# Attention outputs divided by feature, and a new order of units and slots, in an adaLN block

## What was changed

- Outputs: the values' tile is filled with ones and 16 of each 32 columns are overwritten, so the weighing steps give each row sum 16 times, below the 16 features of its head. The copied output is not turned. Eight transfers for each half group put features and sums into two tiles with the features of all heads on partitions. For each pair of groups and half, VectorE takes the reciprocal of 128 x 512 sums and multiplies; the result is the operand of the output product. The turns of outputs and heads are gone.
- Order: attention of group 0 starts after 12 of its 20 slots; slots 18 and 19 of a group stand at the start of its own units, and units stand further ahead of weighing steps.
- The gate and second modulation products move from the last group to the opening; VectorE's work on them is spread over groups 1 to 3.
- Opening: the late weights are loaded after the first group's stacks; projections, rotations and the fourth quad of tokens are cut into pieces between slots; GpSimd adds the rotated queries of quads 2 and 3.

```diff
-OPENING = slots(0, *range(6)) + [("rows", 0, 0)] + slots(0, *range(6, NSLOTS))
+LEAD = 12
+OPENING = slots(0, *range(6)) + [("rows", 0, 0), ("input", 0, 3)] + slots(0, *range(6, 12)) + [("columns", 0, 0), ("gates", 0, 0)]
...
+            def spread(n, half):
+                b, c, first = n // KV_HEADS, n % KV_HEADS // 2, n % 2 * 64
+                cols = slice(half * HALF, (half + 1) * HALF)
...
+                if n >= KV_HEADS:
+                    sp.wait_ge(divided, 2 * c + half + 1)
+                sp.wait_ge(o_copied, n * 2 + half + 1)
+                for head in range(GROUP):
+                    rows = slice(first + HD * head, first + HD * (head + 1))
+                    sp.dma_start(sums[rows, c, cols], o_t[32 * head + HD:32 * head + 2 * HD, half, :]
+                                 ).then_inc(spread_in[half], 16)
+                    sp.dma_start(o_now_t[rows, b, c, cols], o_t[32 * head:32 * head + HD, half, :]
+                                 ).then_inc(spread_in[half], 16)
...
+            sp.dma_start(wmod_sb[:, :, 2 * D:6 * D], mod_rows[:, :, 2 * D:6 * D]).then_inc(in_late, 16)
...
+                if n > 0:
+                    spread(n - 1, 1)
+                spread(n, 0)
                 if n + 1 < NG:
                     move_rows(n + 1, 0)
+            spread(NG - 1, 1)
...
-            def turn_out(n, half, bank):
-                pe.wait_ge(o_copied, n * 2 + half + 1)
-                for t in range(4):
-                    mm = nc.tensor.transpose(bank[:, t * P:(t + 1) * P], o_t[:, half, t * P:(t + 1) * P], ident_sb[:])
-                mm.then_inc(o_turned, 1)
...
+            def second_half(n):
+                pair(n, 18)
+                slots_of(n + 1, 10, 11)
+                pair(n, 20)
+                weigh(n, 3)
...
+            def attend_first(n):
+                pair(n, 0)
+                slots_of(n, 12, 13)
+                pair(n, 2)
+                slots_of(n, 14)
...
             def attend(n):
-                if n > 0:
-                    weigh(n - 1, 7)
+                slots_of(n, 18, 19)
                 pair(n, 0)
+                pair(n, 2)
                 slots_of(n + 1, 0, 1)
...
+            ring_event(("columns", 0, 0))
+            ring_event(("gates", 0, 0))
             pe.wait_ge(rope_read, 3 * QUADS)
-            pe.wait_ge(v_read, QUADS)
-            for n in range(NG - 1):
+            attend_first(0)
+            for n in range(1, NG - 1):
                 attend(n)
             attend_last(NG - 1)
...
-            all_pieces(turn_heads, 2, DC)
-            all_pieces(turn_heads, 3, DC)
             all_pieces(output, 2, 4)
             all_pieces(output, 3, 4)
...
-            nc.gpsimd.memset(v_all[:, :, :, HD:HD + 1], 1.0).then_inc(v_ones, 1)
+            nc.gpsimd.memset(v_all[:], 1.0).then_inc(v_ones, 1)
...
-            def normalise(n, half):
...
+            def divide(n, half):
+                b, c = n // KV_HEADS, n % KV_HEADS // 2
+                cols = slice(half * HALF, (half + 1) * HALF)
+                dve.wait_ge(spread_in[half], SPREAD_IN * (n + 1))
+                nc.vector.reciprocal(sums[:, c, cols], sums[:, c, cols]).then_inc(inverted, 1)
+                dve.wait_ge(inverted, n - 1 + half + 1)
+                nc.vector.tensor_tensor(o_now_t[:, b, c, cols], o_now_t[:, b, c, cols], sums[:, c, cols], ALU.mult
+                                        ).then_inc(divided, 1)
```

More of the change, by code:

```diff
@@ L78, in slots @@
     return [("slot", group, j) for j in which]
-OPENING = slots(0, *range(6)) + [("rows", 0, 0)] + slots(0, *range(6, NSLOTS))
+LEAD = 12
+OPENING = slots(0, *range(6)) + [("rows", 0, 0), ("input", 0, 3)] + slots(0, *range(6, 12)) + [("columns", 0, 0), ("gates", 0, 0)]
 def ring_of_group(n):
-    out = [("rows", n, 1)]
-    if n < NG - 1:
-        out = slots(n + 1, 0, 1, 2) + out + slots(n + 1, 3, 4, 5, 6)
-    if n > 0:
[L92 to L95, removed]
+    ahead = n + 1 < NG
+    if n == 0:
+        out = slots(0, *range(LEAD, NSLOTS)) + slots(1, 0) + [("rows", 0, 1)] + slots(1, *range(1, 14))
+    else:
+        out = slots(n, 18, 19) + (slots(n + 1, 0, 1) if ahead else []) + [("rows", n, 1)]
+        out += slots(n + 1, *range(2, 14)) if ahead else []
+    if ahead:
+        out += [("rows", n + 1, 0)] + slots(n + 1, 14, 15, 16, 17)
     return out
@@ L260, in _ @@
             sp.dma_start(wqkv_sb[:], w_qkv.rearrange("(k p) n -> p k n", p=P)).then_inc(in_w, 16)
[L261 to L265, removed]
+            rope(0)
+            tokens(2)
+            rope(1)
+            sp.dma_start(k_rows, k_feat).then_inc(bounced, 16)
             sp.dma_start(q_rows, q_feat).then_inc(bounced, 16)
-            sp.dma_start(k_rows, k_feat).then_inc(bounced, 16)
             sp.dma_start(masks_sb[:], masks).then_inc(in_attn, 16)
[L269 to L273, removed]
+            tokens(3)
             sp.wait_ge(bounced, 32)
@@ L327, in move_rows @@
                                  max_rows[MAX_PARTS * head:MAX_PARTS * (head + 1), cols]).then_inc(rows_in, 16)
+            def spread(n, half):
+                b, c, first = n // KV_HEADS, n % KV_HEADS // 2, n % 2 * 64
+                cols = slice(half * HALF, (half + 1) * HALF)
+                if n * 2 + half == 0:
+                    for k in range(2):
+                        sp.wait_ge(parts_dma[k], PARTS_DMA * B)
+                if n >= KV_HEADS:
[7 more added lines that the diff above has]
+                                 ).then_inc(spread_in[half], 16)
             load_features(0, loaded_low)
@@ L385, in turn_input, with project, project_values @@
                 pe.wait_ge(ln_x, 4 * q + 4)
-                if q >= 2:
-                    pe.wait_ge(h_ready, (q - 2) * DC + DC)
+                if q == 2:
+                    pe.wait_ge(h_ready, DC)
                 turn_quad(q, slot_ps[:, q % 2, :], x_turned)
-            def project(q):
+            def project(q, j):
                 cols = batch_and_cols(q)[1]
[L393 to L400, removed]
+                if j == 0:
+                    pe.wait_ge(h_ready, q * DC + DC)
+                if q > 0:
+                    pe.wait_ge(rope_read, 3 * (q - 1) + j + 1)
+                for c in range(DC):
+                    mm = nc.tensor.matmul(unit_ps[:, j, :], wqkv_sb[:, c, j * P:(j + 1) * P], h_t[:, c, cols],
+                                          start=(c == 0), stop=(c == DC - 1))
+                mm.then_inc(qk_mm, 1)
+            def project_values(q):
                 if q > 0:
@@ L414, in _ @@
             pe.wait_ge(in_w, 16)
-            project(0)
+            project(0, 0)
+            project(0, 1)
+            project(0, 2)
             turn_input(2)
-            project(1)
-            turn_input(3)
+            project(1, 0)
+            project(1, 1)
+            project(1, 2)
+            project_values(0)
+            project_values(1)
             def slot(m, j, ps):
@@ L475, in ring_event @@
                         pe.wait_ge(rows_out, m * 2 + which + 1)
+                    elif kind == "input":
+                        pe.wait_ge(h_ready, which * DC + DC)
+                    elif kind == "gates":
+                        pe.wait_ge(gates_out, 1)
                     else:
-                        pe.wait_ge(o_normed, m * 2 + which + 1)
+                        pe.wait_ge(cols_out, 2)
                 kind, m, which = entry
@@ L483, in ring_event @@
                     max_rows_turned(m, which, ps)
+                elif kind == "input":
+                    pe.wait_ge(ln_x, 4 * which + 4)
+                    turn_quad(which, ps, x_turned)
+                elif kind == "gates":
+                    gate_products(ps)
                 else:
-                    turn_out(m, which, ps)
+                    more_columns(ps)
             def pair(n, u):
@@ L540, in weigh, with gate_products @@
                 mm.then_inc(pv_mm, 1)
[L542 to L551, removed]
+            def gate_products(ps):
+                pe.wait_ge(cond_r, 1 + B)
+                pe.wait_ge(in_late, 16 * 5)
+                for j, (first, b) in enumerate(((2 * D, 0), (2 * D, 1), (5 * D, 0), (5 * D, 1))):
+                    for k in range(DC):
+                        mm = nc.tensor.matmul(ps[:, j * D:(j + 1) * D], cond_rep[:, k, b, :],
+                                              wmod_sb[:, k, first:first + D], start=(k == 0), stop=(k == DC - 1),
+                                              skip_group_check=True)
@@ L552, in gate_product, with more_columns @@
                 mm.then_inc(gates_mm, 1)
-            def more_columns():
+            def more_columns(ps):
                 pe.wait_ge(in_late, 16 * 5)
[L557 to L579, removed]
@@ L581, in output @@
-            def output(q, t):
[L583 to L588, removed]
+                columns(((4, 3 * D), (5, 3 * D + P), (6, 4 * D), (7, 4 * D + P)), ps)
+            def output(q, t):
+                b = q // 2
```

(250 more changed lines are left out.)

202 lines of the change are left out of this document (94 added, 108 removed).

## What the kernel has to compute

```python
mod = (silu(c) @ wmod).reshape(2, 6, 1, -1)        # sa, ca, ga, sb, cb, gb
ga, gb = sign(ga) * max(|ga|, 0.25), sign(gb) * max(|gb|, 0.25)
h = layernorm(x) * (1 + ca) + sa
q, k, v = rope(h @ Wq), rope(h @ Wk), h @ Wv
scores = q k^T / sqrt(16) + alibi                   # causal
x = x + ga * (softmax(scores) @ v) @ Wo
h = layernorm(x) * (1 + cb) + sb
gate = top-2 of softmax(h @ router_w)
x = x + gb * sum_e gate_e * (silu(h @ down_e) @ up_e)
```

## Baseline

| what | value |
|---|---|
| time, median of 3 runs | 372.64 us (370.32 to 373.46) |
| profiled execution, its own time | 375.03 us |
| its span | 373.2 us |
| mean granted TensorE clock | 0.918 |
| TensorE (PE) busy | 323.8 us, 87% |
| VectorE (DVE) busy | 262.1 us, 70% |
| ScalarE (ACT) busy | 209.0 us, 56% |
| GpSimd (POOL) busy | 30.4 us, 8% |

### Profiler output for the unedited kernel

How to read it: one execution, slowest core, us unless ns; L and a number is a source line. 1 busy time by engine, 2 the same in 40 slices (tenths; PEclk the granted TensorE clock), 3 DMA queues, 4 the chain that set the end, 5 groups by cost and what they waited for, 6 DMA issues and landing times.

```text
span 373.2 us, 7147 instructions
## 1 busy us (share of the span) xinstructions
PE 323.8 (87%) x2800; PEld 181.7 (49%) x2800; DVE 262.1 (70%) x392; ACT 209.0 (56%) x387; POOL 30.4 (8%) x53
## 2 busy tenths in 40 slices
PE   2993687889999999899899899899898799989856
PEld 2663343545344445345445445445444374458844
DVE  4599284996688777887787787787784025367775
ACT  3323220216677767767777777777778607362721
POOL 2013431500000000000000000000000000000020
PEclk9998585855899999999999999999999779999998
DMA  7985635622500900910820730740000000000006
GB/s 236 388 253 162 184 104 159 137 75 48 83 3 4 138 5 5 126 18 4 123 23 4 110 33 4 100 45 4 4 2 3 4 0 3 0 2 0 2 0 226
DMA packets 14882, 26.33 MB, mean 71 GB/s; under 512 B 2577, under 2 KB 7825, under 8 KB 14705
## 3 DMA queue, kind: packets, MB, share of 16 engines
q1 hardware_dynamic: 14848, 25.88, 31.4%
HBM read 18.27 MB, written 7.90 MB: 70 GB/s over the span
## 4 chain that ended last, share of the span: by engine, by line
PE 62%; DVE 13%; issue 9%; ACT 7%; DMA 3%; SPq 3%; POOL 2%; POOLq 0%; ACTq 0%; DVEq 0%
PE unit_ps L536 19%; PE unit_ps L505 13%; PE slot_ps L435 11%; ACT probs L864 4%; DVE neg_max L1134 3%; DMA x_sb<-in_x 3%; PE slot_ps L594 2%; PE unit_ps L398 2%; PE slot_ps L444 2%; PE unit_ps L516 2%; PE unit_ps L594 2%; DVE neg_max L1137 2%; PE slot_ps L550 1%; DVE probs L1100 1%; PE slot_ps L462 1%
## 5 line engine op out<-in xcount | busy, mean ns | idle before, releaser
L864 ACT ACTIVATE probs<-unit_ps 128x512 f32<-128x512 f32 x288 | 158.1, 597 | 67.0 <-PE unit_ps L516 34.2
L1134 DVE TENSOR_REDUCE neg_max<-slot_ps 128x2 f32<-128x1024 f32 (+1 forms) x128 | 143.2, 1152 | 29.6 <-PE slot_ps L444 15.9
L435 PE MATMUL slot_ps<-k_stack,q_stack 56*128 56x512 f32 (+3 forms) x384 | 78.3, 444 | 15.0 <-DMA k_stack<-k_parts 7.6
L505 PE MATMUL unit_ps<-q_stack,k_stack 56*128 56x512 f32 (+3 forms) x384 | 72.3, 414 | 12.4 <-ACT probs L864 9.1
L536 PE MATMUL unit_ps<-probs,v_all 128*32 128x512 f32 (+3 forms) x768 | 79.6, 503 | 0.0
L435 PEld LDWEIGHTS slot_ps<-k_stack,q_stack 56*128 56x128 f32 x384 | 36.7, 202 | 49.5 <-DVE neg_max L1134 19.4
L505 PEld LDWEIGHTS unit_ps<-q_stack,k_stack 56*128 56x128 f32 x384 | 34.4, 192 | 51.9 <-ACT probs L864 46.8
L1137 DVE TENSOR_REDUCE neg_max<-slot_ps 128x4 f32<-128x512 f32 (+1 forms) x32 | 30.0, 953 | 10.7 <-PE slot_ps L444 10.6
L398 PE MATMUL unit_ps<-h_t,wqkv_sb 128*128 128x512 f32 x48 | 27.5, 734 | 0.0
L444 PE MATMUL slot_ps<-masks_sb 64*128 64x64 bf16 (+1 forms) x384 | 25.8, 215 | 0.0
L536 PEld LDWEIGHTS unit_ps<-probs,v_all 128*32 128x32 f32 x768 | 16.2, 108 | 15.1 <-ACT probs L864 6.9
(11 more groups left out here) (112 smaller groups left out, 286.7 us busy)
## 6 DMA issues: line engine op xcount, KB each, us to landing
q_parts<-early SPq DMA_DIRECT2D x16, 256.0 KB
q_stack<-q_parts SPq DMA_DIRECT2D x14, 256.0 KB
q_stack<-q_parts SPq DMA_DIRECT2D x18, 128.0 KB
x_sb<-in_x SPq DMA_DIRECT2D x4, 512.0 KB, 7.5
out_y<-x_sb SPq DMA_DIRECT2D x8, 256.0 KB, 2.5
k_stack<-k_parts SPq DMA_DIRECT2D x14, 128.0 KB
ropeq_sb<-in_rope_q SPq DMA_DIRECT2D x2, 768.0 KB, 8.8
k_stack<-k_parts SPq DMA_DIRECT2D x18, 64.0 KB
```

What stands on the lines that cost most here:

```text
L435: mm = nc.tensor.matmul(ps[:, at:at + width], q_stack[buf][rows, s, tile * P:(tile + 1) * P], k_stack[buf][rows, lo:hi], start=(i == 0), s ...
L505: last[r] = nc.tensor.matmul(banks[r][:, at:at + width], k_stack[buf][rows, kt * P:(kt + 1) * P], q_stack[buf][rows, s, q_lo:q_lo + width] ...
L864: nc.scalar.activation(probs[:, u % P_RING, :], unit_ps[:, u % 3, :], ACT.Exp).then_inc(unit_exp, 1)
L1134: nc.vector.tensor_reduce(into[:, :, heads[0]], bank[:, :, 0:width], AX.X, ALU.max, negate=True).then_inc(slot_max, 1)
```

## Forecast, written ahead of the run

TensorE was taken to bound the steady stretch and, alone, the last group, with VectorE's maxima pacing the opening; savings of 8 (opening), 7 (steady) and 13 us (end) sum to 28 us, giving 345 us, 80% range 333 to 359.

## On the chip

Slower: a run takes 14.2% more time than it did.

The changed kernel took 427.95 us (median of 4 runs, 421.85 to 430.38) against 371.86 us for the kernel before (370.32 to 373.46). The ratio is 1.142, with a 95% interval of 1.135 to 1.150: it is slower by a seventh. The profiled execution spans 425.1 us against 373.2, at a mean granted TensorE clock of 0.862 against 0.918.

A forecast was written before the change was run, and what follows sets the result against it.

The forecast's parts named there:

- VectorE's division stays off the path: Steady stretch: dividing outputs by their sums on VectorE was taken to add no time, beside a gain of 7 us.
- copy and division: End, last spread: copy and division together were put at some 2 us of the 8.5 us counted against the gains.
- The forecast's own bad case: Sixteen more issues a group on SyncE delay row maxima 4 us in seven groups, late weights stall the opening: 374 us.
- The end: Last group and tail: work moved out and turns gone, less the last spread's unhidden part, net 13 to 14 us saved.
- The opening: Attention starts after 12 slots instead of 20: eight maxima fewer, 9.2 us, gate products added; 8 us net saved.
- the steady stretch: Middle groups: TensorE bounds, 89 to 98% busy; losing output transposes saves about 1.2 us a group, 7 us over six.
- the turns of outputs: Steady stretch: each group loses eight transposes of an output tile, about 1.2 us of its period; 7 us over six groups.
- the products moved out of the last group: Last group: columns and gate products leave it, saving 3.54 and 5.14 us.
- its turns: Last group: turns and head transposes inside it go, saving about 3.6 us more.

## Looking back

### Why the prediction was wrong

The forecast was 345 us and faster; the kernel took 427.95 us, 1.142 times as long as before.

**The step that failed: "VectorE's division stays off the path".** It does not. The divisions of the outputs by their sums, one for each half of a pair of groups, stand between the row maxima of the scores in VectorE's queue, which runs in order; while one waits for its transfers or runs, no maximum is taken, TensorE gets no free pair of PSUM for the next score slot, and its own queue stops too, units and weighing steps included. This is the main cause of the outcome: with the first six of its eight divisions alone left out the changed kernel took 371.53 us, 56.4 us less, as long as the kernel before. The trace of the changed kernel shows 45.2 us of it directly, as 21.0 us of waits, 20.1 us of reciprocals and 4.1 us of multiplications; from 138 us to the last output copy TensorE stood idle for 41.0 us ahead of score slots, 40.9 of them for maxima, and for 0.4 us once the divisions were out. Behind the stops TensorE's granted clock fell, in one place to 0.50, half its full speed; TensorE's busy time for that stretch was 174.38 us at a mean of 0.87, against 159.85 us at 1.00 without them.

**Two reasons of about equal weight.** Moving the divisions later, so that nothing waited for transfers, gave 404.31 us; a cheap operation in place of the reciprocals gave 399.86 us; both gave 369.89 us. Each repairs half or less of the 56.4 us (for the cheap operation 6.7 of its 28.1 us lie behind the last output copy), and the pair a little more than the two together, since TensorE's granted clock in that stretch came back to 1.00 only with both (0.89 and 0.91 with one).

- The reciprocal was never sized. The old one read 128 x 16 sums in 252 ns; the change feeds it 128 x 512, each sum 16 times, at 3.35 us. The kernel before had the rows for this: its reciprocals took 204 ns for 128 x 8 and 252 ns for 128 x 16, 6.0 ns for each further element, and so, as an estimate, 3.2 us for 512. A multiplication by a constant on the same tile took 0.42 us, an eighth. The forecast allowed some 2 us for "copy and division" together; the copy (0.58), reciprocal (3.35) and multiplication (0.69) are 4.6 us. The Trainium skill, page "VectorE: DVE Perf Modes", section "Walkthrough: the 8-slice pipeline in each mode", says that the reciprocal is an iterative divide with a repeat count of 8, and gives no time. The rows here agree that it is several times as slow, but not on the count: from 16 to 512 elements each further one costs 6.2 ns, and in a multiplication of two tiles 1.04 ns (692 ns for 512, 1224 for 1024), a factor of six.
- The transfers' delay was looked for in the wrong queue. The forecast's own bad case let their issues on SyncE hold up the row maxima by 4 us a group, which would give 374 us. No such wait shows: of the 10.6 us that TensorE stood idle ahead of units from 138 us to the last output copy, 10.3 went to ScalarE, and without the six divisions it changed nothing to leave 96 transfers out as well (371.72 against 371.53 us). What came late was the transfers themselves: each half group's eight are issued one by one at some 0.6 us, behind row moves and ten loads, and between 100 and 300 us they took a median of 6.2 us from issue to landing, where the whole kernel's fastest took 1.9. That the loads issued just ahead of them make them late is likely, but was not tried. The Trainium skill, page "DMA: Bandwidth & Descriptors", section "Latency and other measured facts", speaks of about 2 us of fixed cost for a transfer; the fastest here agrees, and the median in the busy stretch is three times that.

**The end was forecast 13 to 14 us shorter; its tail became 16.5 us longer.** From the last output copy to the end the kernel before took 42.9 us, the changed one 59.4. The forecast set the new path against the old turns by length alone and did not read VectorE's order: the division of the first half of the last pair stood behind the second layer norm's inverses, which wait for square roots that ScalarE takes only after its last copy. Moving that one division ahead, in the kernel without the first six, gave 363.6 us against 371.53. The rest is partly the two reciprocals: with a multiplication by a constant in their place the tail was 52.7 us (last copy at 344.9, span 397.6). The final product itself also became slower: 7.04 us at a granted clock of 1.00 before, 5.89 and 6.27 us in two pieces at 0.64 and 0.59 now, behind 9 and 7 us in which TensorE was busy for 0.04 and 0.17 us. These parts overlap and do not add up to the 16.5 us.

**What held.** The opening was forecast 8 us shorter, as eight maxima fewer (9.2 us) less the gate products; the first exponential starts at 74.6 instead of 83.6 us, 9.0 earlier. That the size fits is partly luck: in the chain of the kernel after, the gate products (5.84 us) and their copy (1.02 us) stand right ahead of that exponential, so the rest of the opening gave some 16 us, and what gave it beyond the maxima was not tried. That TensorE bounds the steady stretch held too: it was 93 to 95% busy from 100 to 260 us in the kernel before, by windows of 40 us (the forecast's 89 to 98% does not stand on the page, which gives tenths). Gains in the attention exist as well: without the six divisions, first exponential to last copy took 236.6 us against 246.7. That is 10.1 us, where the steady stretch and the last group together had been put at about 19: 7 us for the turns of outputs, 8.7 for the products moved out of the last group and 3.6 for its turns. Why the rest is missing was not tried. So the forecast savings were real in kind, and even without the six divisions the new tail used up nearly all of them: -8.7 us in the opening, -10.1 in the attention and +17.5 in the tail (60.4 us) leave the span 1.3 us shorter than before.

### What to carry to other kernels

An operation in a queue that feeds the bottleneck is off the critical path only as long as that queue has time to spare: before one is put between the steps that feed the bottleneck, read what it waits for and place it where that has already landed, or else every step behind it waits as well. A small operation that is made wider has to be sized anew by its own row, not by that of its neighbours; the reciprocal is an example, for which the kernel before already had rows of two widths. When work is taken out of the bottleneck engine and given to transfers and another engine, compare the new path step by step with that engine's order, in the tail above all.

### What was not expected of the hardware

- A reciprocal of 128 x 512 took 3.35 us, where a multiplication of two tiles of that shape took 0.69 us and one by a constant 0.42 us.
- A stop of VectorE cost more than its length: 45.2 us of stops cost 56.4 us (53.2 by the spans of the profiled executions). TensorE's busy time for the same products rose by 14.5 us (159.85 to 174.38), as its granted clock fell from 1.00 to 0.87; with half of each stop gone the clock was still 0.89 or 0.91.
- Ninety-six transfers of 32 KB, 3 MB in all, beside the group loads changed the time by less than could be measured (371.72 and 371.53 us), where no division waited for them.
